# Loops over pairs of chunks written out in four kinds of stage of a twelve-stage kernel

**Trace summary.** One profiled execution on the slowest core, in us unless ns is written; L12 is line 12 of the kernel. 1 busy time (PEld: TensorE's weight loads), 2 busy tenths in 40 slices (PEclk: granted clock), 3 DMA queues, 4 the chain that ended last, 5 costly groups with the idle time before them and its releaser, 6 DMA issues. The chain is left out here.

```text
span 2806.5 us, 45395 instructions
## 1 busy us (share of the span) xinstructions
PE 2186.5 (78%) x13269; PEld 1643.8 (59%) x13270; DVE 1725.0 (61%) x4300; ACT 1082.7 (39%) x2668; POOL 831.4 (30%) x757
## 2 busy tenths in 40 slices
PE   4987967967377831675999932875999899989999
PEld 3874557857366721563555521764887555548887
DVE  5556965663477358932466678805666678855555
ACT  1753316741044101443444312552333266653332
POOL 2544525537414830575000011872000122210000
PEclk9998968975596555797999965987999899989999
DMA  4110001166705774354222271652000234400000
GB/s 158 39 45 25 1 33 35 38 218 141 180 5 204 158 213 113 89 116 114 46 62 61 62 166 51 136 111 71 0 0 5 71 78 101 98 19 8 7 7 8
DMA packets 283975, 217.00 MB, mean 77 GB/s; under 512 B 103139, under 2 KB 254480, under 8 KB 280752
## 3 DMA queue, kind: packets, MB, share of 16 engines
q1 hardware_dynamic: 249648, 181.06, 23.3%
q0 software_dynamic: 34176, 34.09, 7.1%
HBM read 148.95 MB, written 65.17 MB: 76 GB/s over the span
## 5 line engine op out<-in xcount | busy, mean ns | idle before, releaser
L162 POOL TENSOR_TENSOR fields<-ln_t,power 128x4 f32<-128x4 f32 x96 | 98.1, 1052 | 352.7 <-DVE ln_t L155 352.6
L3424 DVE TENSOR_REDUCE s_mx<-s_sa 128x2 f32<-128x512 f32 x256 | 165.4, 685 | 40.0 <-PE s_sa L3574 38.5
L3504 ACT ACTIVATE s_e<-s_sc 128x512 f32<-128x512 f32 x256 | 149.2, 600 | 84.0 <-PE s_sc L3598 81.1
L3170 PE MATMUL s_z<-s_t,s_mix_h 128*128 128x256 f32 x768 | 171.3, 379 | 0.0
L2089 POOL DMA_INDIRECT acc_dram<-s_yo,s_to_i x96 | 152.1, 1585 | 38.2 <-issue 23.3
L2074 POOL DMA_INDIRECT s_xg<-rows_dram,s_from_i x96 | 94.1, 980 | 221.1 <-DVE s_to_i L2208 193.0
L3170 PEld LDWEIGHTS s_z<-s_t,s_mix_h 128*128 128x128 f32 x768 | 145.8, 190 | 20.6 <-issue 1.0
L2426 PE MATMUL s_hu<-s_xgt,s_w 128*128 128x128 f32 x768 | 121.8, 307 | 37.8 <-issue 35.9
L2426 PEld LDWEIGHTS s_hu<-s_xgt,s_w 128*128 128x128 f32 x768 | 103.4, 209 | 47.7 <-issue 43.6
L191 PE MATMUL s_tp<-ident,xn 128*128 128x128 f32 x192 | 39.5, 343 | 107.4 <-DVE xn L181 105.8
L3220 PE MATMUL s_z<-xnt,s_wt_w 128*128 128x512 f32 x256 | 117.6, 614 | 1.5 <-ACT xnt L197 1.5
(11 more groups left out here) (550 smaller groups left out, 5853.2 us busy)
## 6 DMA issues: line engine op xcount, KB each, us to landing
s_w<-in_L_ffn_W_dram SPq DMA_DIRECT2D x96, 256.0 KB, 2.9
s_share<-share_dram SPq DMA_DIRECT2D x32, 512.0 KB, 6.5
acc_dram<-s_zero SPq DMA_DIRECT2D x24, 512.0 KB, 5.8
acc_dram<-fields SPq DMA_DIRECT2D x4, 2048.0 KB, 10.6
fields<-acc_dram SPq DMA_DIRECT2D x16, 512.0 KB, 6.8
table_dram<-s_table_rows SPq DMA_DIRECT2D x2, 3136.0 KB, 9.4
s_wg<-in_L_ffn_w_gate_dram SPq DMA_DIRECT2D x64, 96.0 KB
s_wu<-in_L_ffn_w_up_dram SPq DMA_DIRECT2D x64, 96.0 KB
```

Source lines behind the costliest of these rows:

```text
L162: pool.tensor_tensor(core.rstd[:, tiles], core.ln_t[:, 2, tiles], core.power[:, 0:CT], ALU.pow).then_inc(s.scale_ready.sem, 1)
L3170: last = pe.matmul(bank(n)[:, o, :], weights[:, f, o * P:(o + 1) * P], src[:, f, :], start=f == 0, stop=f == HALF - 1)
L3424: dve.tensor_reduce(mx[:, i, t, 2 * pairs:2 * pairs + 2], sa[:, n % 2, :, :], AX.X, ALU.max).then_inc(max_done.sem, 1)
L3504: act.activation(e[:, n % RING, :, :], sc[:, n % 2, :, :], ACT.Exp).then_inc(exp_done.sem, 1)
```

**Old kernel.**

| what | before |
|---|---|
| median of 3 runs | 2806.51 us (2804.28 to 2810.53) |
| the profiled execution's own time | 2808.23 us |
| its span in the profile | 2806.5 us |
| TensorE matmul busy | 2186.5 us, 78% |
| VectorE busy | 1725.0 us, 61% |
| ScalarE busy | 1082.7 us, 39% |
| GpSimd busy | 831.4 us, 30% |
| instructions in the profile | 45395 |
| DMA packets on the two instruction queues | 74 (1.21 MB) and 77 (0.63 MB) |

**Task.**

```python
x = x + 0.5 * _L1_ffn_ref(_layernorm(x, axis=-1), ...)
x = x + _L1_attn_ref(_layernorm(x, axis=-1), ...)
...
x = x + _L2_attn_ref(_layernorm(x, axis=-1), ...)
...
# layer 3: attention over 256 keys in 16 heads; feed-forward of five ternary products
scores = jnp.einsum('bhqd,bhkd->bhqk', q, k) / jnp.sqrt(jnp.float32(D_HEAD))
attn = jax.nn.softmax(scores, axis=-1)
ctx = jnp.einsum('bhqk,bhkd->bhqd', attn, v)
...
h = jax.nn.silu(_tlin(x, w1_w, w1_s)) * _tlin(x, w2_w, w2_s)
h = jax.nn.gelu(_tlin(h, h1_w, h1_s), approximate=False)
h = jax.nn.gelu(_tlin(h, h2_w, h2_s), approximate=False)
return _tlin(h, w3_w, w3_s)
```

**Change tried.** The helper no longer makes a hardware loop. It calls the body once for each chunk, with the chunk's number as a Python integer, so each engine's program holds every chunk's instructions one after the other, with constant counts and addresses. Order of work, buffers and semaphores are as before.

```diff
 def each_pair(eng, first, last, body):
 
-    assert first % 2 == 0 and last % 2 == 0
-    with eng.Fori(first // 2, last // 2) as pair:
-        for u in range(2):
-            body(pair * 2 + u, u)
+    for c in range(first, last):
+        body(c, c % 2)
```

**Estimate beforehand.** It took TensorE or the ring of products and evictions as the bound, loop work costing only where an engine runs dry; 0.89 + 0.3 + 1 + 0.3, about 2.5 us, off 2806.51 gave 2804.0 us, 2796 to 2811 in 8 of 10.

**Outcome.** About level: a run takes 0.19% more time than it did.

The changed kernel took 2811.92 us, median of 16 executions (2807.04 to 2829.04), beside 2807.01 us before (16 executions, 2804.28 to 2810.53). The ratio is 1.0019, 95% interval 1.0010 to 1.0028: slower by about 5 us. Five of the 16 executions were over 2814 us; of the kernel before none was, here or in any later comparison.

The account below looks back on a forecast made before the run.

Parts of the forecast that it names:

- the turn of the loop in layer-3 attention: Last attention stage: additions 34.12 us apart across the turn, 33.23 inside a pair; writing it out should save 0.89 us.
- its exit: Leaving the loop of the last attention stage: perhaps 0.3 us saved by writing it out.
- 1 us in layer-2 attention: Attention stage of layer 2, TensorE busy 290.51 of 320 us: 1 us saved, estimated from the layer-3 turn.
- 0.3 in layer 1: Short attention stage of layer 1: estimated saving of 0.3 us.
- nothing in the feed-forward: Two layer-3 feed-forward stages: TensorE has no idle time at the turn, so six loop iterations in each give nothing.
- the rows that were read as a gain: Layer-3 attention, additions of chunks 3, 4 and 5 at 2360.72, 2394.84 and 2428.07 us, taken to show 0.89 us to save.
- the sum: All stages: 0.89 + 0.3 + 1 + 0.3, about 2.5 us saved.
- the way to the other side: Three attention stages: TensorE waits for code, 1 us in each of twelve chunks, about 2816 us; slower by over 0.2%: 0.17.

**Why the prediction was wrong.**

It forecast 2804.0 us (2796 to 2811), no change that could be told and if anything a gain; measured were 2811.92 us against 2807.01, slower by 0.19% (0.10 to 0.28%).

**The gains were there for the most part, but not all where they were forecast.** The forecast took 0.89 us for the turn of the loop in layer-3 attention, 0.3 for its exit, 1 us in layer-2 attention, 0.3 in layer 1 and nothing in the feed-forward. In two traces of the changed kernel layer-3 attention took 294.13 and 293.71 us instead of 296.34, layer-2 attention 319.16 and 319.28 instead of 320.09, layer-1 attention 67.96 and 68.13 instead of 68.05, so in layer 1 there was no gain. The 0.89 us were misread: the stretch across the turn held a wait of TensorE of 0.40 us for the maxima of a batch's scores, with a code load of TensorE while they were on their way. With the loops kept and that wait put behind two matmuls, the same two stretches took 33.65 and 33.24 us, which leaves 0.4 us for the turn. The sign of what was to come thus lay in the rows that were read as a gain. Nor was the turn the only place where a loop cost time: inside a pair one of the two batches of a chunk took 17.27 us in the loop kernel and 17.08 us in the changed one; with TensorE alone written out it stayed at 17.27 us, so that part belongs to the loops of the other engines. The feed-forward stood still as forecast, but for 0.05 us that each newly written-out chunk lost (35.10 instead of 35.05 us).

**The step that failed is that the sum had no price for the added code.** It came in only as the way to the other side, and there as TensorE waiting for its own instructions, 1 us in each of twelve written-out chunks (by the loops' bounds they are fourteen). That its 2816 us lie nearer to the measured time than the forecast does is luck, as that mechanism isn't in the traces: the written-out chunks of the feed-forward run without a gap; in layer-3 attention the idle time ahead of the weight loads of the row scores that no releaser explains fell from 22.2 to 19.8 us; and at the waits for the maxima TensorE started within 0.12 us of their landing. What the added code did instead was to get in the way of data.

**The main cause is TensorE's code loads, which delay the small transfers that TensorE waits for at the start of a batch of layer-3 attention, and the clock that falls after some of these waits.** With TensorE's loop in that stage written out alone, the kernel took 2812.79 us against 2808.71, ratio 1.0016 (1.0007 to 1.0025), as much as the whole change (1.0019 and 1.0013 in two comparisons). In its trace one 16 KB code load beside three 8 KB transfers, with nothing else moving, made the last of these land after 3.3 us instead of 1.9 and TensorE idle 1.93 us instead of 0.52; the granted clock of the next 5 us was 0.70 instead of 1.00, and the batch took 14.78 us instead of 12.20. Another load cost 1.1 us at another batch. This is no single case: in the eleven traces of this kernel and its variants these transfers were made 528 times. Of the 431 that had no code load of TensorE beside them while they were under way none took over 2.6 us (median 1.86); of the 97 that had one 26 did, up to 3.68 us.

**In the kernel that lost most, the clock is the larger part.** With the three attention stages alone written out, the kernel took 2817.2 us against 2809.09, and 7 of 10 executions were over 2814 us; in the trace TensorE idled 1.17 us and was then granted 0.50, 1.2 GHz, for some 24 us, and the stage took 304.43 us. The mean granted clock of a whole execution was 0.857 on average in those seven and 0.861 in the three others. I estimate from the unrounded difference, 0.0043 of 2807 us, that the seven spent some 24 us more at half clock, worth some 12 us; they were 11.8 us longer. With TensorE's wait put behind two matmuls, the same kernel took 2808.45 us against 2808.71 before, none of 11 over 2814. An execution either falls into this or doesn't, and this fits the spread of the changed kernel, 2806 to 2829 us, where the kernel before stayed within 2803 to 2813 in all comparisons: its seven executions over 2814 us had a clock of 0.856 on average, the other twenty 0.859. It doesn't show as all of the loss: with TensorE alone written out in all stages the kernel took 2813.45 us against 2809.09 at the same mean clock, 0.8595.

**It also depends on where the loads fall.** The feed-forward alone written out cost nothing (ratio 1.0002, 0.9993 to 1.0011). With all written out but TensorE's loop in layer-3 attention the kernel was still a little slower (1.0009, 1.0000 to 1.0018), so keeping that loop doesn't take the loss away: in the trace a load fell on another batch of the loop, which waited 1.71 us.

The Trainium skill, "Runtime: NRT & Kernel Launch", section "Instruction fetch mechanics", says that code is streamed in 16 KiB blocks on a DMA queue of the sequencer's own, that crossing a block is mostly hidden, and that kernels prefer full unrolling where possible. The block size agrees for TensorE's queue (1.52 MB in 93 packets), and at the waits read here the crossing was hidden from the engine that fetches, as it started within 0.12 us of the landing of its data; the preference didn't pay here, and the measurement decides. The Trainium skill, "DMA: Bandwidth & Descriptors", section "Issuing engines are not separate DMA queues", says that transfers started by ScalarE, SyncE or GpSimd end up on the same 16 DMA engines and interleave there. The 1.93 us against 0.52 us would fit code loads sharing them as well; how a load of 16 KB holds up a transfer for 1.4 us no run here shows.

**What stays open.** Both traces of the changed kernel itself are of short executions (2808.13 and 2806.09 us), so how the 5 us of a usual one divide isn't known; that they come from waits and a clock like these is inferred from the kernels whose traces caught them and from the clocks of its executions. With all loops written out and TensorE's wait put behind two matmuls the kernel took 2806.34 us against 2805.89, ratio 1.0007 (0.9997 to 1.0017), an interval that overlaps the one without the move, so it isn't shown that the move heals the whole change. The trace with TensorE's loop of layer-3 attention alone written out is of an execution of 2811.03 us, and that stage was only 1.5 us longer in it than in the trace before, as other batches were shorter. Where the 4 us sit when TensorE alone is written out in all stages isn't known either. Another part sits in the untouched second mixture feed-forward of layer 2: it took 283.12 to 287.04 us, 285.3 on average, in the six traces with the attention of layers 1 and 2 written out on all engines, and 282.70 to 283.62 us, 283.1 on average, in the five others. Between the second and third scatter of its last round 3.6 to 4.6 us passed in the six, and 2.3 to 2.8 us in the five. In the six a load of TensorE's code ran within 3 us behind the start of the second scatter; but it did so with TensorE alone written out too, where 2.64 us passed, so the load isn't shown to be the cause there.

**What to carry to other kernels.**

Code is traffic: before a loop is written out, look for the small transfers that an engine waits for with no slack, count the code loads in the stretch in which these are under way, and expect the loads to fall elsewhere with every change of code ahead of them. Where the granted clock stands at full, price a wait of TensorE by what the clock does after it, not by its length; here two independent matmuls moved ahead of the wait were worth about 8 us in the kernel that lost most. Before a longer stretch at the turn of a loop is booked as the loop's price, read what ended the waits in it: here 0.4 of 0.89 us was a late transfer. A profile of a short execution can show a gain where the median shows a loss, so compare the times and mean clocks of the executions as well as the stages of one.

**What the hardware showed that was not expected.**

One 16 KB code load with three 8 KB transfers and nothing else in the queues lengthened TensorE's wait from 0.52 to 1.93 us. Waits alike in length differed in what came after: behind 1.14, 1.15, 1.17, 1.37, 1.71 and 1.93 us windows of 5 us with a granted clock of 0.50 to 0.74 followed, and behind 1.16, 1.17 and 1.26 us in other traces it stayed at 1.00. Nor did the length of the wait tell how long the clock stayed down: some 24 us behind 1.17 us, some 3 us behind 1.93. And constant counts and addresses are not always faster for TensorE: 32 output products took 3.78 us written out and 3.73 us in the loop, in each of the six chunks of the loop, and 3.78 us in both kernels in the last two chunks, which both have written out; the cause stays open.
